# DeepFM kernel: six embedding columns fetched row by row instead of five, one in each of tiles 2 to 7, shared by the SP and ScalarE queues

## What was changed

Six columns instead of five go by rows: field 25 in each of the tiles 2 to 7 (before: field 25 in the tiles 2, 3, 5 and 6 and field 24 in tile 6). SyncE takes the first 128, 128, 96, 80, 80 and 92 rows of them (604; before 512), ScalarE the other 164 (before 128). ScalarE issues its share at five places in each of the tiles 2 to 5 (13, 10, 5, 8 and 5 rows, one place ahead of group 4 and one ahead of group 6); before at three places (12, 10 and 10). In the last two tiles block 12 comes between block 10 and block 11 instead of ahead of both, and in tile 7 the column is copied home after group 5.

```diff
-FINE_BLOCKS = BLOCKS[:GROUPS - 2] + [[KB - 1]] + [[k] for k in BLOCKS[GROUPS - 2]]
+FINE_BLOCKS = BLOCKS[:GROUPS - 2] + [[KB - 3], [KB - 1], [KB - 2]]
-ALONE = [(2, FIELDS - 1), (3, FIELDS - 1), (5, FIELDS - 1), (6, FIELDS - 2), (6, FIELDS - 1)]
+ALONE = [(t, FIELDS - 1) for t in range(2, TILES)]
-BY_SP = len(ALONE) - 1
+BY_SP = [P, P, 96, 80, 80, 92]
-FINE_ORDER = [*range(SPLIT_FIELD), *range(FIELDS - 2, FIELDS), *range(SPLIT_FIELD, FIELDS - 2)]
+FINE_ORDER = [*range(SPLIT_FIELD + 2), *range(FIELDS - 2, FIELDS), *range(SPLIT_FIELD + 2, FIELDS - 2)]
 BATCHES_BEFORE = {4: 2, 5: 5, 6: 7, 7: 10}
-ACT_ROWS = {0: 12, 1: 10, 4: 10}
+ACT_ROWS = {0: 13, 1: 10, 3: 5, 4: 8, 5: 5}
+ACT_TILES = range(2, TILES - 2)
...
+            runs = [(c, b, min(b + RUN, n)) for c, n in enumerate(BY_SP) for b in range(0, n, RUN)]
...
-                elif t in FINE and g > SPLIT_GROUP:
-                    pe.wait_ge(gathered_pair[t][g - SPLIT_GROUP - 1], 2 * GATHERED)
+                elif t in FINE and g >= SPLIT_GROUP:
+                    pe.wait_ge(gathered_pair[t][blocks(t)[g][0] - 2 * SPLIT_GROUP], 2 * GATHERED)
...
+            away = [(c, b) for c, n in enumerate(BY_SP) for b in range(n, P)]
+
             def fetch(t, g):
 
-                n = (t - 2) * RUN + sum(ACT_ROWS[a] for a in ACT_ROWS if a < g)
-                if n < P:
-                    if n == 0:
-                        act.wait_ge(rows_alone_ready, 1)
-                    load_alone(act, mybir.EngineType.Activation, BY_SP * P + n, BY_SP * P + n + ACT_ROWS[g])
+                if t not in ACT_TILES or g not in ACT_ROWS:
+                    return
+                n0 = (t - ACT_TILES[0]) * sum(ACT_ROWS.values()) + sum(ACT_ROWS[a] for a in ACT_ROWS if a < g)
+                n1 = min(n0 + ACT_ROWS[g], len(away))
+                if n0 == 0:
+                    act.wait_ge(rows_alone_ready, 1)
+                while n0 < n1:
+                    c, b = away[n0]
+                    n = min(RUN - b % RUN, n1 - n0)
+                    load_alone(act, mybir.EngineType.Activation, c, b, b + n)
+                    n0 += n
...
                 squares(1 - p)
+                fetch(t, 3)
                 x_part(t, p, 4)
-                if t in ALONE_OF:
+                if t in ALONE_OF and t < TILES - 1:
                     bring_home(t, p)
-                if not first:
-                    fetch(t, 4)
-                for g in range(5, len(blocks(t))):
+                fetch(t, 4)
+                x_part(t, p, 5)
+                if t == TILES - 1:
+                    bring_home(t, p)
+                fetch(t, 5)
+                for g in range(6, len(blocks(t))):
                     x_part(t, p, g)
```

More of the change, by code:

```diff
@@ L69 @@
 SPLIT_FIELD = 4 * SPLIT_GROUP
-FINE_ORDER = [*range(SPLIT_FIELD), *range(FIELDS - 2, FIELDS), *range(SPLIT_FIELD, FIELDS - 2)]
-BATCH_ROWS = RUN
+FINE_ORDER = [*range(SPLIT_FIELD + 2), *range(FIELDS - 2, FIELDS), *range(SPLIT_FIELD + 2, FIELDS - 2)]
 BATCHES_TO_VECTORS = 2
@@ L253, in deepfm, with load_alone @@
         table_bytes = table.bitcast(U8).rearrange("n e -> (n e)")
-        def load_alone(engine, kind, n0, n1):
-            c, b = divmod(n0, P)
-            q, i = divmod(b, RUN)
+        def load_alone(engine, kind, c, b0, b1):
+            q, i = divmod(b0, RUN)
             found = nc.values_load_multi_w_load_instructions(
-                rows_alone[q:q + 1, c * RUN + i:c * RUN + i + n1 - n0], engines=[kind], min_val=0,
+                rows_alone[q:q + 1, c * RUN + i:c * RUN + i + b1 - b0], engines=[kind], min_val=0,
                 max_val=(len(ALONE_FIELDS) * VOCAB - 1) * ROW_BYTES,
                 skip_runtime_bounds_check_because="VectorE clamps the row numbers")[1]
-            for j, at in enumerate(found):
-                engine.dma_start(emb_alone(c, c + 1)[b + j:b + j + 1, :].bitcast(U8),
+            for b, at in enumerate(found, b0):
+                engine.dma_start(emb_alone(c, c + 1)[b:b + 1, :].bitcast(U8),
                                  table_bytes[bass.ds(at, ROW_BYTES)].unsqueeze(0)).then_inc(alone_loaded[c], 16)
@@ L282, in _ @@
             sp.wait_ge(rows_alone_ready, 1)
[L283 to L286, removed]
+            runs = [(c, b, min(b + RUN, n)) for c, n in enumerate(BY_SP) for b in range(0, n, RUN)]
+            for run in runs[:BATCHES_TO_VECTORS]:
+                load_alone(sp, mybir.EngineType.SP, *run)
             sp.dma_start(vectors_all[:, :], vectors.to_broadcast((P, H2 + H3))).then_inc(vectors_loaded, 16)
-            while done < BATCHES_TO_NUMBERS * BATCH_ROWS:
-                load_alone(sp, mybir.EngineType.SP, done, done + BATCH_ROWS)
-                done += BATCH_ROWS
+            for run in runs[BATCHES_TO_VECTORS:BATCHES_TO_NUMBERS]:
+                load_alone(sp, mybir.EngineType.SP, *run)
             sp.wait_ge(w_lo_ready, CHUNKS)
@@ L293, in _ @@
             sp.dma_start(xnum_rows, x_num_rows).then_inc(num_loaded, 16)
-            late = done
+            late, done = runs[BATCHES_TO_NUMBERS:], 0
             for t in range(2, TILES):
-                while t in BATCHES_BEFORE and done < late + BATCHES_BEFORE[t] * BATCH_ROWS:
-                    load_alone(sp, mybir.EngineType.SP, done, done + BATCH_ROWS)
-                    done += BATCH_ROWS
+                for run in late[done:BATCHES_BEFORE.get(t, 0)]:
+                    load_alone(sp, mybir.EngineType.SP, *run)
+                done = max(done, BATCHES_BEFORE.get(t, 0))
                 sp.wait_ge(xnum_ready, t - 1)
                 load_xnum(t, t % 2)
-            while done < BY_SP * P:
-                load_alone(sp, mybir.EngineType.SP, done, done + BATCH_ROWS)
-                done += BATCH_ROWS
+            for run in late[done:]:
+                load_alone(sp, mybir.EngineType.SP, *run)
             sp.wait_ge(y_ready, TILES)
@@ L674, in tile @@
                 x_part(t, p, 0)
-                if not first:
-                    fetch(t, 0)
+                fetch(t, 0)
                 split_chunks(1)
                 x_part(t, p, 1)
-                if not first:
-                    fetch(t, 1)
+                fetch(t, 1)
                 split_chunks(2)
```

## The program it belongs to

```python
lin = bias + x_num @ w_num + lin_cat[fid, x_cat].sum(axis=1)
vn = x_num[:, :, None] * v_num[None, :, :]
vc = v_cat[fid, x_cat]                       # the lookups: 1024 x 26 rows
v = jnp.concatenate([vn, vc], axis=1)
sum_v = v.sum(axis=1)
interactions = 0.5 * (sum_v * sum_v - (v * v).sum(axis=1)).sum(axis=1, keepdims=True)
deep_in = jnp.concatenate([x_num, vc.reshape(vc.shape[0], -1)], axis=1)
# deep: three layers 1677 -> 1024 -> 512 -> 256 with ReLU, then one output column
# result: lin + interactions + deep output
```

## Where the time went without the edit

| | us |
|---|---|
| median of 3 executions | 278.28 (277.98 to 278.35) |
| the profiled execution | 278.02 |
| its span in the profile | 276.2 |
| TensorE matmul (PE) busy | 243.0 (88%) |
| GpSimd (POOL) busy | 193.4 (70%) |
| VectorE (DVE) busy | 124.4 (45%) |
| ScalarE (ACT) busy | 87.9 (32%) |
| mean granted TensorE clock | 0.981 of full speed |

### One profiled run, no edit

The page is one execution under the profiler, slowest core; times in us unless marked ns, Lnnn a source line. Parts: engine busy times, 40 slices in busy tenths (PEclk is TensorE's granted clock), DMA queues, the critical chain, the costliest instruction groups (busy, mean ns, idle before and its releaser), DMA issues. The chain is left out here.

```text
span 276.2 us, 4628 instructions
## 1 busy us (share of the span) xinstructions
PE 243.0 (88%) x1168; PEld 192.3 (70%) x1168; DVE 124.4 (45%) x299; ACT 87.9 (32%) x163; POOL 193.4 (70%) x211
## 2 busy tenths in 40 slices
PE   0097759999999988999799989999799999999895
PEld 0054437788788866888488867887588887888684
DVE  2866644737741704245241714245142544255553
ACT  3799964523120402213030402213030222213151
POOL 4777777777777777777777777777777777777300
PEclk9999995999999999999999999999899999999999
DMA  6888896444234332334234332433333322332300
GB/s 186 258 264 278 263 280 174 27 53 85 33 25 35 30 31 26 29 27 39 28 27 33 35 28 27 32 27 35 30 28 30 29 24 27 29 26 27 22 0 2
DMA packets 13027, 18.56 MB, mean 67 GB/s; under 512 B 5301, under 2 KB 6713, under 8 KB 13001
## 3 DMA queue, kind: packets, MB, share of 16 engines
q0 software_dynamic: 6496, 6.77, 28.6%
q10 hardware_dynamic: 3312, 7.90, 8.4%
q1 hardware_dynamic: 3192, 3.60, 4.5%
HBM read 18.25 MB, written 0.00 MB: 66 GB/s over the span
## 5 line engine op out<-in xcount | busy, mean ns | idle before, releaser
L329 POOL DMA_INDIRECT emb<-in_table,rows x203 | 192.6, 949 | 64.3 <-issue 61.6
L374 PE MATMUL acc<-w_hi,x_hi 128*128 128x512 f32 x208 | 90.5, 435 | 4.1 <-ACT x_hi L626 4.1
L374 PE MATMUL acc<-w_lo,x_hi 128*128 128x512 f32 x208 | 84.9, 408 | 0.0
L382 PE MATMUL acc<-w_hi,x_lo 128*128 128x512 f32 x208 | 68.2, 405 | 0.0
L626 ACT ACTIVATE x_hi<-xT 128x256 fp32r<-128x256 f32 (+1 forms) x58 | 20.8, 359 | 140.7 <-PE xT L356 118.0
L821 DVE TENSOR_TENSOR x_lo<-xT,x_hi 128x256 fp32r<-128x256 f32 (+1 forms) x58 | 22.8, 394 | 91.1 <-ACT x_hi L626 90.9
L374 PEld LDWEIGHTS acc<-w_hi,x_hi 128*128 128x128 f32 x208 | 40.6, 195 | 15.8 <-ACT x_hi L626 8.0
L382 PEld LDWEIGHTS acc<-w_hi,x_lo 128*128 128x128 f32 x208 | 40.3, 195 | 10.1
L374 PEld LDWEIGHTS acc<-w_lo,x_hi 128*128 128x128 f32 x208 | 40.9, 197 | 6.3
L356 PE MATMUL xT<-ident,emb 128*128 128x128 f32 x104 | 22.2, 286 | 25.6 <-DMA emb<-in_table,rows 25.6
L356 PEld LDWEIGHTS xT<-ident,emb 128*128 128x128 f32 x104 | 13.6, 144 | 35.5 <-DMA emb<-in_table,rows 18.1
(11 more groups left out here) (105 smaller groups left out, 220.8 us busy)
## 6 DMA issues: line engine op xcount, KB each, us to landing
raw<-in_W ACTq DMA_DIRECT2D x15, 512.0 KB, 5.0
emb_early<-in_table SPq DMA_DIRECT2D x256, 0.3 KB
raw<-in_table SPq DMA_DIRECT2D x256, 0.3 KB
emb<-in_table,rows POOLq DMA_INDIRECT x203, 3.3
raw<-in_table ACTq DMA_DIRECT2D x128, 0.3 KB
raw<-in_W SPq DMA_DIRECT2D x3, 512.0 KB, 6.6
emb<-in_w_num SPq DMA_DIRECT2D x1, 504.8 KB, 4.2
raw<-in_v_num SPq DMA_DIRECT2D x1, 416.0 KB
```

Source lines behind the costliest of these rows:

```text
L329: pool.indirect_dma_start(emb[p][:, f * ROW:(f + 1) * ROW], None, table, bass.IndirectOffsetOnAxis(ap=rows[p][:, f:f + 1], axis=0),).then_ ...
L374: pe.matmul(acc[p][h][:, :], x_hi[slot(t, p, g)][:, n * P:(n + 1) * P], w[:, k, h * BANK:(h + 1) * BANK], start=False, stop=False)
L382: mm = pe.matmul(acc[p][h][:, :], x_lo[slot(t, p, g)][:, n * P:(n + 1) * P], w1_hi[:, k, h * BANK:(h + 1) * BANK], start=False, stop=ends ...
```

## On the chip

New time over old: 1.0123, so slower.

The changed kernel is slower: 281.69 us median (281.34 to 282.44) against 278.31 us, a ratio of 1.0123, 95% interval [1.011, 1.0137]. The forecast was 277.0 us, faster.

What follows compares the result with a forecast made beforehand. The prediction took GpSimd's gathers as the bound: one gather fewer gives -1.25 us, with ScalarE's delay covered and SyncE's list in time, so 277.0 us, range 276.5 to 278.2.

Steps and rivals of the forecast that it cites:

- the gathers bound the kernel before, and one less is worth about 1 us: GpSimd's 203 gathers follow one another every 1.25 us; one fewer makes the last land 1.25 us earlier, at about 259.9.
- the price of ScalarE's new fetches: Tiles 2 to 5: five rows take some 1.8 us; with index loads ahead of group 6, may cost TensorE up to 1 us.
- the freed 1.25 us: Time gained by gathers coming 1.25 us earlier; it and more was to cover TensorE's delay from ScalarE's new places.
- tile 5's stall of 1.87 us: TensorE's stall in tile 5 shrinks by 1.25 us, and perhaps with it the 1.7 us of slow clock.
- SyncE's list: SyncE's 92 extra rows and their loads end near 252, before tile 7's copy near 256.
- The rival that was named, a slower clock in tile 7: TensorE stalls on several groups of tile 7, its clock falls, the tail pays 1.7 us: 278.8 us; no separate chance given.

## Review

### Why the prediction was wrong

The forecast was 277.0 us, 1.25 us faster; measured were 281.69 us, 3.4 us slower than before.

**The main cause.** The change puts 41 instead of 32 row fetches a tile on ScalarE's queue, and 26 instead of 12 index loads in all (a load brings the row numbers into registers ahead of a batch of fetches), and the two together are longer than the gaps between ScalarE's own steps. So it delivers `x_hi`, the rounded transposes that TensorE multiplies, late: from tile 2 on TensorE waits 10.8 us for it instead of 2.1 us. Its waits for gathers fell by 4.1 us in return. With ScalarE's fetches taken out and all else of the change kept, the kernel took 277.52 us, 0.34% less than the kernel before; so the fetches cost about 4 us, more than the whole loss. With 25 of the 26 loads taken out and all rows kept it took 277.75 us, 0.3% less than before; with all loads and only 26 rows 277.09 us, 0.38% less. Neither alone does it. Per tile the sum of both is 16 us before and 23 us in the changed kernel; at 18 us, in the kernel before with its rows spread over the five places, nothing was lost.

**Right: the gathers bound the kernel before, and one less is worth about 1 us.** Without ScalarE's fetches the change brought 278.51 to 277.52 us. The forecast's 1.25 us was a little too much. GpSimd gained most of it (its last gather starts at 256.56 us instead of 257.66), but at the end of that kernel TensorE was the later one: its last wait for a gather in tile 7 was 0.85 us ahead of group 3, and behind that none reached 0.2 us.

**Wrong: the price of ScalarE's new fetches.** The forecast scaled 3.68 us for ten row issues to 1.8 us for five, named their index loads without a price, allowed up to 1 us of delay for TensorE, and let the freed 1.25 us cover it. This is the step that failed, by its size. The loads went in at nothing, although the timeline before showed them: in tile 5 `x_hi` ended at 193.05 and the first of the ten rows was issued at 195.30, with only the 0.25 us copy in between. The load took 2.38 us, longer than the issue of five rows (1.65 us). Only the new place ahead of group 6 was looked at. But the first place of a tile, with 13 rows for 12, took 5.1 to 7.3 us from `x_hi` to the last row (tiles 2 to 5) where ScalarE has 5.2 us before its next step, as its fetch crosses a run of 32 rows in two of the tiles and its load took 3.0 us in another. The second place, with ten rows as before, took 4.4 to 5.7 us where there are 4.05 us (4.3 to 4.7 us before). Together they made stalls of 2.04, 1.27 and 1.12 us in group 2 of the tiles 3 to 5. The place ahead of group 5 gave a stall of 1.2 us a tile and the one ahead of group 6 0.46 to 1.37 us: 2.8 to 4.6 us in each of the tiles 3 to 5, where up to 1 us had been allowed for. In tile 3 a slow clock came on top, 0.83 over the 10 us behind the stall of 2.04 us.

**What the new loads cost depends on where they begin.** The ten numbers of the second place of tile 3 took twice as long in the changed kernel as before:

```profile
L259 ACTq TENSOR_LOAD <-rows_alone x1: 1169/1169/1169, 117.1 to 117.1; - x1
...
L258 ACTq TENSOR_LOAD <-rows_alone x1: 2382/2382/2382, 117.7 to 117.7; - x1
```

Before, they began at number 12 of their run of 32, in the changed kernel at number 6. All 102 loads of ScalarE in the kernel before, the changed one and the three others with their loads in place follow this: a load that begins at a multiple of four takes about 0.24 us for every four registers and 0.21 us for each one left over, any other about 0.21 us for every single one, both on top of some 0.26 us (an estimate fitted to these loads, within 0.3 us of each). With batches of 12, 10 and 10 rows one load in three began off a multiple of four, in the changed kernel 15 of 26. Worked out the same way (an estimate), the 26 loads would take 21 us instead of 33.5 us had they all begun at a multiple of four. No run has the change with such borders, so whether that would have saved it stays open.

The Trainium skill, DMA: Bandwidth & Descriptors, section "Latency and other measured facts", puts the floor of a `tensor_load` at about 600 ns. The trace agrees in size only: the shortest of the 26 took 472 ns, less than that floor, and the median one 1258 ns. By the page's figure 14 more of them are 8.4 us of ScalarE's queue (an estimate); measured were 15.5 us more.

**Wrong: that tile 5's stall of 1.87 us would shrink by 1.25 us, and perhaps the slow clock with it.** This is TensorE's wait for a gather in the middle of that tile. In the changed kernel it vanished, because TensorE was late. In the kernel without ScalarE's fetches it was there in full, 1.91 us, with the granted clock again at 0.83 over the 9.9 us around it:

```profile
195.90:205.80 9.90, 9.62 (x41) 7.76 (x42) 3.63 (x15) 2.32 (x5) 7.46 (x9) 0.83 0.31 27
```

Gathers and TensorE had both moved ahead by about 1.1 us, and the stall with them.

**Right: SyncE's list.** Its 92 more rows ended at 251.5 us, as forecast (near 252), ahead of tile 7's copy at 261.45 us (257.1 us without ScalarE's fetches), and cost nothing.

**The rival that was named, a slower clock in tile 7, did not occur:** from 240 us on the granted clock of the changed kernel was 1.00 and TensorE had no stall on a gather; without ScalarE's fetches it was 1.00 there too, behind the 0.85 us stall. The slow clock came elsewhere, in tile 3, behind a stall on ScalarE.

### What to carry to other kernels

Work issued from an engine's queue has to be priced as all that the queue holds, the register loads ahead of the DMAs too, and laid into each gap between that engine's own deadlines, not against the engine's busy share: ScalarE was 31% busy here and was the bottleneck. When work moves from a bounding engine to an idle one, first look at how many us the idle one has between two steps that others wait for; here the step from 18 to 23 us a tile turned a gain of 1 us into a loss of 3.4 us. A small overrun also grows: the same rows in three places instead of five cost 27 us more, 16 us of it in longer stalls and 11 us in slower matmuls between them (granted clock 0.943 against 0.994). And where batches of row numbers are cut, their borders count: at a multiple of four a load of ten numbers took 1.2 us, elsewhere 2.4 us.

### What the runs showed of the hardware

- An index load on ScalarE took 0.5 to 3.2 us, by the number of its registers and by where it begins (ScalarE's 102 loads in five kernels, us):

| registers | 1 | 4 | 5 | 8 | 10 | 12 | 13 |
|---|---|---|---|---|---|---|---|
| begins at a multiple of four | 0.56 | 0.49 to 0.77 | 0.71 to 0.72 | 0.85 | 1.16 to 1.22 | 0.97 to 0.98 | 1.21 to 1.31 |
| begins elsewhere | 0.46 to 0.47 | 1.08 to 1.10 | 1.29 to 1.34 | 1.92 to 1.95 | 2.35 to 2.38 | - | 2.97 to 3.02 |

- The same load took the same time with and without the rows behind it (2993 and 2986 ns, 2382 and 2354 ns), so it isn't the traffic.
- On SyncE a load for 32 rows took 2.1 us, one for 28 rows 1.9 us and one for 16 rows 1.2 us; all of them begin at a multiple of four.
- ScalarE's queue issued row fetches beside its ACTIVATE: without a load ahead of them (the first at 173.38 us, the ACTIVATE at 173.59 us), and in the changed kernel behind a load too, where the ACTIVATE is long enough (load from 92.91 us, ACTIVATE from 93.18 to 94.77 us, first fetch at 94.31 us).
- A row fetch with its address in a register costs 0.33 us of the issuing queue on ScalarE (4.36 us for 13).
- TensorE's granted clock was 0.83 over the 10 us behind stalls of 1.87 us (tile 5 before), 2.04 us (tile 3 of the changed kernel) and 1.91 us (tile 5 without ScalarE's fetches). It did not fall behind every stall of that length: behind 1.94 us (tile 5 with one index load) and 2.00 us (tile 3 with the loads and one row each) it stayed at 1.00.
